# Both halves' recurrence roots under one Sqrt table, a regrouped start load, and new orders, in an eight-core sequence model

## The chip, the cores and the metric

The kernel runs on the eight cores of one Trainium2 chip, each core on one batch entry, without talking to the others. A core has TensorE (PE; PEld is its weight load), VectorE (DVE), ScalarE (ACT), GpSimd (POOL) and SyncE (SP), which here only issues DMAs. The time is that of the slowest core, in microseconds on the device. Everything is float32.

## The reference, cut to what matters

Four layers, each followed by a sum with its input and a layer norm. Per core, x is 256 x 256 (256 positions, 256 channels).

```python
def _L0_attn_ref(x, Wa, Wx, ba, bx, Lam):          # layer 1: gated recurrence
    r = sigmoid(x @ Wa.T + ba);  i = sigmoid(x @ Wx.T + bx)
    a = exp(-8 * softplus(-Lam) * r)
    u = sqrt(1 - a**2) * (i * x)
    # scan over positions: h = a * h + u
def _L0_ffn_ref(x, ...):                           # layer 2: 8 experts, hidden 128 to 512, top 2 of a router
    h = x @ down_w + down_b
    # out = sum of gate * (gelu(gelu(h * mask) @ w1 + b1) @ w2 + b2) + 0.1 * shared expert
    # out = out @ up_w + up_b + gelu(x) @ core_w + core_b
def _reference_tuple_inner(x, w_qkv, w_out, decay): # layer 3: linear attention, decayed scans of k and k*v
    # out = q * scan(k * v) / sum(q * scan(k)) @ w_out, q and k through elu + 1
def _L1_ffn_ref(x, W1, W2, W3):                    # layer 4
    # (fwht(silu(x @ W1.T) * (x @ W3.T))) @ W2.T
x = layernorm(x + layer(x))                        # four times
```

With s the decay step, a = exp(-s), the square root is sqrt(1 - a^2). Before, it is taken of (1 + a^2) tanh(s), which equals 1 - a^2. Since tanh(s/2) = (1 - a)/(1 + a), it is also (1 + a) sqrt(tanh(s/2)).

## The kernel before, in words

The 256 positions of a core are two halves of 128, h = 0 and 1, and every step exists once for each half. The halves are staggered: while half 0 is in layer 2, half 1 still finishes layer 1, and so on. Every engine has one list of steps, written out by hand at the end of its block (TensorE from line 516, ScalarE from 748, VectorE from 1116), and executes it strictly in that order; a step waits for the semaphores of the steps that feed it and of those that free its PSUM bank.

Layer 1, in names: gate_products (L282) gives r and i of a half in two column blocks each; gate (L685) takes their tanh; decay_step (L852) makes s; tanhs (L678, L679) makes a and tanh(s); square and gate_w (L835, L841) make 1 - a^2 on VectorE; root (L689) is its square root; gated_x (L846), step_input (L861), scans (L871) and states (L876) end in y = x + state. Exp and Tanh share a table of ScalarE, Sqrt has another, Gelu and Tanh share a third; a change of table is an ACT_TABLE_LOAD.

Then turn_y (L342) transposes y, ln1 (L880 to L882, and POOL's L1226 for the power) and ln1_end (L886) normalize it to x1, to_channels (L348) turns it back, down (L355) and h_act (L708, gelu_h) feed the experts. first(h, t) (L392) and second(h, t) (L417) are the two matmuls of hidden tile t (21 a half, experts of 4, 4, 3, 3, 2, 2, 1, 1 tiles and the shared one); hidden (L717) is the Gelu between them; combine (L952, L954, L950) weighs an expert's output by its gate into the mixture and frees one of two output banks; idle (L330) is the output of the experts that are not chosen, which depends on biases only. The Walsh-Hadamard transform of layer 4 is moved into its weights: hadamard (L303), had_copy (L665), unfold (L1066) and butterflies (L1077). keep_warm (L289) are matmuls without use. Layer 3 is qkv (L458), the Exp of keys and queries (L736), scans on VectorE, denominators (L466), turn_inverses (L472), attention_out (L487); layer 4 is ff_first (L500), ffn on ScalarE and VectorE (L745, L1010, L1014), ff_second (L512). All of SP's loads are in one queue: vectors, x0 with WA, WX, x1 with the constants, then eleven weight pieces.

## Time and profile before

| | us |
|---|---|
| median of 3 runs (lowest to highest) | 89.15 (88.81 to 89.79) |
| profiled execution | 89.51 |
| its span, slowest core (others) | 87.7 (85.7 to 87.5) |
| busy in the span: PE, PEld, DVE, ACT, POOL | 78.4, 67.8, 58.1, 39.6, 9.1 |
| table loads of ScalarE | 7 of 1.283 |

TensorE is busy for 89% of the span and VectorE for 66%; the share of the chain of waits that lies on TensorE is 63%. Of forty slices of 2.2 us, TensorE is below nine tenths in five of the first ten, and then only in those at 48 and 55 us and at the very end. The transfers of the weights keep the DMA engines busy until about 31 us.

### The profile page before, as it was taken

Reading aid. Unit: us, or ns where it says so; the run is one execution under the profiler, and the core shown is the slowest. Engines: PE = TensorE matmul, PEld = TensorE weight load, DVE = VectorE, ACT = ScalarE, POOL = GpSimd, SP = SyncE. Lnnn points to the kernel's source line nnn. Section 1 sums busy time; section 2 is a strip of 40 time slices with the busy share of each in tenths; the row PEclk is TensorE's granted clock in tenths of the full one; section 3 lists DMA queues with packets and bytes.
Section 4 is the critical chain, followed back from the end, with each engine's and each line's share of the span. In section 5 each row is a group of like instructions: output and inputs, shape, how many; then the busy total and the mean of one; then the engine's idle time right before and its main releaser. Section 6 shows DMA issues by size and latency. Waiting matters only on the chain.

```text
span 87.7 us, 1602 instructions; the slowest of 8 cores (85.7 to 87.7 us)
## 1 busy us (share of the span) xinstructions
PE 78.4 (89%) x560; PEld 67.8 (77%) x560; DVE 58.1 (66%) x203; ACT 39.6 (45%) x112; POOL 9.1 (10%) x24
## 2 busy tenths in 40 slices
PE   5938995998999999999999799799999999999920
PEld 3718972456789999998997597599998969999900
DVE  0470268998999695866978769175998472529650
ACT  6201499599718763889960110314323021312710
POOL 6000002300300200002000332020003020001000
PEclk9999999999999999999999999999999999999999
DMA  0899999999999810000000000000000000000011
GB/s 7 116 247 307 271 307 326 312 324 325 364 318 321 332 49 0 7 0 0 0 0 0 0 0 7 0 4 0 0 0 0 0 0 7 0 0 0 0 60 60
DMA packets 2473, 8.93 MB, mean 102 GB/s; under 512 B 409, under 2 KB 674, under 8 KB 2082
## 3 DMA queue, kind: packets, MB, share of 16 engines
q1 hardware_dynamic: 2466, 8.84, 32.6%
q8 instruction: 4, 0.07, 0.3%
q14 instruction: 3, 0.02, 0.1%
HBM read 8.57 MB, written 0.26 MB: 101 GB/s over the span
## 4 chain that ended last, share of the span: by engine, by line
PE 63%; ACT 12%; DVE 11%; DMA 6%; issue 2%; POOL 1%; SPq 0%; DVEq 0%
PE bank L500 15%; PE bank L417 9%; PE bank L392 8%; DMA weights_sb<-in_start 6%; PE bank L512 6%; PE bank L458 3%; ACT L689 3%; PE bank L282 3%; PE bank L487 2%; PE bank L303 2%; PE bank L435 2%; ACT L736 1%; ACT L669 1%; PE bank L444 1%; PE bank L330 1%
## 5 line engine op out<-in xcount | busy, mean ns | idle before, releaser
L500 PEld LDWEIGHTS bank<-x_turned,weights_sb 128*128 128x128 f32 x128 | 15.3, 192 | 0.4
L500 PE MATMUL bank<-x_turned,weights_sb 128*128 128x128 f32 x128 | 15.6, 275 | 0.0
L717 ACT ACTIVATE expert_hidden<-bank,vectors_sb 128x128 f32<-128x128 f32 x42 | 13.2, 374 | 5.3 <-PE bank L392 5.1
L417 PE MATMUL bank<-weights_sb,expert_hidden 128*128 128x128 f32 x80 | 12.8, 281 | 0.7 <-DVE mixture L954 0.5
L392 PE MATMUL bank<-gelu_h,weights_sb 128*128 128x128 f32 x84 | 13.1, 279 | 0.2 <-ACT gelu_h L708 0.2
L417 PEld LDWEIGHTS bank<-weights_sb,expert_hidden 128*128 128x128 f32 x80 | 10.6, 191 | 1.7 <-issue 1.6
L392 PEld LDWEIGHTS bank<-gelu_h,weights_sb 128*128 128x128 f32 x84 | 11.2, 191 | 0.7 <-ACT gelu_h L708 0.4
L745 ACT ACTIVATE expert_hidden<-bank 128x128 f32<-128x128 f32 x16 | 4.3, 278 | 14.5 <-PE bank L500 14.4
L289 PE MATMUL bank<-warm 128*128 128x128 f32 (+1 forms) x24 | 7.8, 485 | 0.9 <-DVE warm L1085 0.9
L512 PE MATMUL bank<-weights_sb,expert_hidden 128*128 128x256 f32 x32 | 8.5, 383 | 0.1
L1010 DVE SCALAR_TENSOR_TENSOR expert_hidden<-expert_hidden,bank 128x128 f32<-128x128 f32 x16 | 4.5, 279 | 5.6 <-ACT expert_hidden L745 5.6
L1226 POOL TENSOR_TENSOR ln_rstd<-ln_rstd,neg_half 128x1 f32<-128x1 f32 x7 | 4.0, 567 | 37.6 <-DVE ln_rstd L882 37.6
L289 PEld LDWEIGHTS bank<-warm 128*128 128x128 f32 x24 | 5.1, 284 | 2.9 <-issue 2.0
L282 PE MATMUL bank<-weights_sb 128*128 128x128 f32 x32 | 5.0, 319 | 1.7 <-DMA weights_sb<-in_start 1.7
L954 DVE SCALAR_TENSOR_TENSOR mixture<-bank,gates_tok,mixture 128x128 f32<-128x128 f32 x14 | 4.9, 350 | 2.1 <-PE bank L417 1.4
L282 PEld LDWEIGHTS bank<-weights_sb 128*128 128x128 f32 x32 | 4.7, 232 | 2.0 <-DMA weights_sb<-in_start 2.0
L512 PEld LDWEIGHTS bank<-weights_sb,expert_hidden 128*128 128x128 f32 x32 | 5.4, 191 | 0.8 <-DVE expert_hidden L1014 0.3
L458 PE MATMUL bank<-x_turned,weights_sb 128*128 128x128 f32 x48 | 6.0, 277 | 0.0
L458 PEld LDWEIGHTS bank<-x_turned,weights_sb 128*128 128x128 f32 x48 | 5.6, 192 | 0.1
L1014 DVE TENSOR_TENSOR expert_hidden<-bank,expert_hidden 128x128 f32<-128x128 f32 x16 | 4.7, 291 | 0.5
L669 ACT ACT_TABLE_LOAD x3 | 3.8, 1283 | 0.8 <-PEq L1312 0.7
L665 ACT ACTIVATE x_turned<-bank 128x256 f32<-128x256 f32 x4 | 1.5, 383 | 5.8 <-PE bank L348 5.8
(153 smaller groups left out, 111.6 us busy)
## 6 DMA issues: line engine op xcount, KB each, us to landing
weights_sb<-in_weights SPq DMA_DIRECT2D x3, 1024.0 KB, 19.9
weights_sb<-in_weights SPq DMA_DIRECT2D x4, 512.0 KB, 10.2
weights_sb<-in_weights SPq DMA_DIRECT2D x2, 768.0 KB, 14.8
weights_sb<-in_start SPq DMA_DIRECT2D x1, 400.0 KB, 6.7
weights_sb<-in_start SPq DMA_DIRECT2D x1, 384.0 KB, 5.6
weights_sb<-in_weights SPq DMA_DIRECT2D x1, 384.0 KB, 15.6
weights_sb<-in_weights SPq DMA_DIRECT2D x1, 264.0 KB, 10.1
weights_sb<-in_start SPq DMA_DIRECT2D x1, 256.0 KB, 5.7
```

What stands on the lines that cost most here:

```text
L282: last = pe.matmul(gate_out(h, g, c), w[:, col:col + P], x[h][:, kt, :], start=kt == 0, stop=kt == CT - 1)
L289: pe.matmul(outs[1][:, 0:width], warm[:].broadcast_to([P, P]), warm[:].broadcast_to([P, width]), start=True, stop=True)
L392: pe.matmul(first_bank[n][:, 0:P], w[:, col:col + P], h_gelu[h][:], start=True, stop=True).then_inc(hid_z[h].sem, 1)
L417: last = pe.matmul(outs[n % 2][:, 0:L], hid[h][:, t, :], w[:, EW2[e] + j * P:EW2[e] + (j + 1) * P], start=j == 0, stop=j == HID[e] // P - 1)
L458: last = pe.matmul(bk[:, c * P:(c + 1) * P], w[:, col:col + P], x2_t[h][:, kt, :], start=kt == 0, stop=kt == CT - 1)
L500: last = pe.matmul(in_ring(h, j)[:, g * P:(g + 1) * P], w[:, col:col + P], x3_t[h][:, kt, :], start=kt == 0, stop=kt == CT - 1)
L512: last = pe.matmul(ff_out[h][:, 0:D], ff_hid[h][:, j, :], w[:, W2 + j * D:W2 + (j + 1) * D], start=j == 0, stop=j == FT - 1)
L669: act.activation(ser[:, 4, 0:1], of[:, :], function).then_inc(table_loaded.sem, 1)
L717: act.activation(hid[h][:, t, :], first_bank[h * NT + t][:, 0:P], ACT.Gelu, bias=b).then_inc(hid_ready[h].sem, 1)
L954: ins = dve.scalar_tensor_tensor(out=mix[h][:], in0=bk, scalar=gate_tok[h][:, ORDER[o]:ORDER[o] + 1], in1=mix[h][:], op0=ALU.mult, op1=ALU ...
L1010: dve.scalar_tensor_tensor(out=t_, in0=t_, scalar=1.0, in1=in_ring(h, j)[:, 0:P], op0=ALU.add, op1=ALU.mult).then_inc(ff_silu[h].sem, 1)
L1014: dve.tensor_tensor(ff_hid[h][:, j, :], in_ring(h, j)[:, P:2 * P], ff_t[h][:, j, :], ALU.mult).then_inc(ff_ready[h].sem, 1)
```

## The change

The root is taken of tanh(s/2), and (1 + a) is multiplied into the gated x: weight(h) replaces square(h) and gate_w(h) on VectorE, and root(h) waits for ScalarE's own tanh alone. On ScalarE both roots now stand behind the gates r of both halves, so that one Sqrt load serves both. The start load is cut into x0 with the first half of WA, the second half of WA, WX with x1, and the constants. The third hidden tile goes to output bank 1 instead of ring bank 2, the sum of the idle experts to bank 7 instead of bank 4. shared_tenth on POOL follows the first rstd. Every engine's list is in a new order.

```diff
-        idle_bank = outs[1]
+        idle_bank = turn[1]
-        first_bank = [ring[n % 3] if n < MORE else (ring + outs)[(n - MORE) % 5] for n in range(HALVES * NT)]
+        first_bank = [(outs[1] if n == 2 else ring[n % 3]) if n < MORE else (ring + outs)[(n - MORE) % 5] for n in range(HALVES * NT)]
...
-            load_start(X0, WX, x0_wa_loaded)
-            load_start(WX, X1_COLS, wx_loaded)
-            load_start(X1_COLS, START_COLS, x1_cst_loaded)
+            load_start(X0, WA + CT * P, x0_wa_loaded)
+            load_start(WA + CT * P, WX, wa_loaded)
+            load_start(WX, CST, wx_x1_loaded)
+            load_start(CST, START_COLS, cst_loaded)
...
                 for c in range(CT):
+                    if h == 0 and g == 0 and c == 1:
+                        keep_warm(2, P)
+                        pe.wait_ge(wa_loaded.sem, 16)
...
             def tanhs(h):
                 act.wait_ge(s_ready[h].sem, s_ready[h].nth(CT - 1))
+                act.activation(th_a[:, :, at(h)], step_s[:, :, at(h)], ACT.Tanh, scale=0.5).then_inc(a_tanh[h].sem, 1)
                 act.activation(decay_a[:, :, at(h)], step_s[:, :, at(h)], ACT.Exp, scale=-1.0).then_inc(a_exp[h].sem, 1)
-                act.activation(th_a[:, :, at(h)], step_s[:, :, at(h)], ACT.Tanh).then_inc(a_tanh[h].sem, 1)
...
             def root(h):
-                act.wait_ge(a_w[h].sem, a_w[h].nth())
-                act.activation(root_a[:, :, at(h)], sq_a[:, :, at(h)], ACT.Sqrt).then_inc(a_root[h].sem, 1)
+                act.wait_ge(a_tanh[h].sem, a_tanh[h].nth())
+                act.activation(root_a[:, :, at(h)], th_a[:, :, at(h)], ACT.Sqrt).then_inc(a_root[h].sem, 1)
...
-            def square(h):
+            def weight(h):
                 dve.wait_ge(a_exp[h].sem, a_exp[h].nth())
-                dve.tensor_tensor(sq_a[:, :, at(h)], decay_a[:, :, at(h)], decay_a[:, :, at(h)], ALU.mult).then_inc(a_sq[h].sem, 1)
-
-            def gate_w(h):
-                dve.wait_ge(a_sq[h].sem, a_sq[h].nth())
-                dve.wait_ge(a_tanh[h].sem, a_tanh[h].nth())
-                dve.scalar_tensor_tensor(out=sq_a[:, :, at(h)], in0=sq_a[:, :, at(h)], scalar=1.0, in1=th_a[:, :, at(h)], op0=ALU.add, op1=ALU.mult)\
-                    .then_inc(a_w[h].sem, 1)
+                dve.wait_ge(gx_ready[h].sem, gx_ready[h].nth())
+                dve.scalar_tensor_tensor(out=weighted[:, :, at(h)], in0=decay_a[:, :, at(h)], scalar=1.0, in1=gated[:, :, at(h)], op0=ALU.add, op1=ALU.mult)\
+                    .then_inc(weighted_ready[h].sem, 1)
...
             gate(0, 0, 0)
             gate(0, 0, 1)
+            tanhs(0)
             gate(0, 1, 0)
-            tanhs(0)
             gate(0, 1, 1)
-            root(0)
             gate(1, 0, 0)
             gate(1, 0, 1)
+            tanhs(1)
+            root(0)
+            root(1)
             had_copy(0)
```

In the pieces of the order below, bank0 to bank7 are the PSUM banks and 128x2x128 are both channel blocks of a half. On ScalarE, from the first r tanh (tanh_r) of half 0 to the Gelu table, before:

```order
L685 ACTIVATE tanh_r<-bank1,half_gate_bias 128x128
L685 ACTIVATE tanh_i<-bank2,half_gate_bias 128x128
L678 ACTIVATE decay_a<-decay_step 128x2x128
L679 ACTIVATE tanh_a<-decay_step 128x2x128
L685 ACTIVATE tanh_i<-bank3,half_gate_bias 128x128
L689 ACT_TABLE_LOAD
L689 ACTIVATE root_a<-square_a 128x2x128
L685 ACT_TABLE_LOAD
L685 ACTIVATE tanh_r<-bank7,half_gate_bias 128x128 x2
L665 ACTIVATE hadamard_half_0<-bank0 128x512
L678 ACTIVATE decay_a<-decay_step 128x2x128
L679 ACTIVATE tanh_a<-decay_step 128x2x128
```

and now:

```order
L695 ACTIVATE tanh_r<-bank1,half_gate_bias 128x128
L688 ACTIVATE tanh_half_step<-decay_step 128x2x128
L689 ACTIVATE decay_a<-decay_step 128x2x128
L695 ACTIVATE tanh_i<-bank2,half_gate_bias 128x128
L695 ACTIVATE tanh_i<-bank3,half_gate_bias 128x128
L695 ACTIVATE tanh_r<-bank7,half_gate_bias 128x128 x2
L688 ACTIVATE tanh_half_step<-decay_step 128x2x128
L689 ACTIVATE decay_a<-decay_step 128x2x128
L699 ACT_TABLE_LOAD
L699 ACTIVATE root_a<-tanh_half_step 128x2x128 x2
L675 ACTIVATE hadamard_half_0<-bank0 128x512
L679 ACT_TABLE_LOAD
```

The first root moved behind the r gates and the step activations of half 1; two of the three loads around the roots are gone, and the Gelu load follows the first Hadamard copy. On VectorE, from the state's sum of half 0 to the turned x1, before:

```order
L876 TENSOR_TENSOR x_plus_state<-state,weights_sb 128x2x128
L852 TENSOR_SCALAR decay_step<-tanh_r,four_softplus 128x128 x2
L880 BN_STATS ln_stats_0<-bank6 128x6
L881 BN_AGGR ln_mean_var_0<-ln_stats_0 128x2
L882 TENSOR_SCALAR ln_rstd_0<-ln_mean_var_0 128x1
L835 TENSOR_TENSOR square_a<-decay_a 128x2x128
L1066 TENSOR_TENSOR weights_sb<-hadamard_half_0,bank1 128x512
L841 SCALAR_TENSOR_TENSOR square_a<-square_a,tanh_a 128x2x128
L1066 TENSOR_TENSOR weights_sb<-hadamard_half_0,bank1 128x512
L886 TENSOR_SCALAR x1_tok_0<-bank6,ln_mean_var_0,ln_rstd_0 128x256
L1066 TENSOR_TENSOR weights_sb<-hadamard_half_1,bank3 128x512 x2
L856 COPY x1_turned_0<-bank6 128x256
```

and now:

```order
L881 TENSOR_TENSOR x_plus_state<-state,weights_sb 128x2x128
L1071 TENSOR_TENSOR weights_sb<-hadamard_half_0,bank1 128x512
L885 BN_STATS ln_stats_0<-bank6 128x6
L886 BN_AGGR ln_mean_var_0<-ln_stats_0 128x2
L887 TENSOR_SCALAR ln_rstd_0<-ln_mean_var_0 128x1
L1114 COPY bias_up_core<-bank4 128x256
L891 TENSOR_SCALAR x1_tok_0<-bank6,ln_mean_var_0,ln_rstd_0 128x256
L1071 TENSOR_TENSOR weights_sb<-hadamard_half_0,bank1 128x512
L861 COPY x1_turned_0<-bank6 128x256
L1071 TENSOR_TENSOR weights_sb<-hadamard_half_1,bank3 128x512 x2
```

Between the statistics and x1 stand now one copy of a bias instead of two unfolds and two steps of half 1's root; one unfold moved ahead of the statistics. On TensorE, from the denominators of half 0's attention to the first product of layer 4, before:

```order
L466 MATMUL bank<-weights_sb,q_k 128x128 x2
L417 MATMUL bank<-weights_sb,expert_hidden 128x128 x3
L472 MATMUL bank<-weights_sb,inverse_wide 128x128 x2
L417 MATMUL bank<-weights_sb,expert_hidden 128x128 x5
L487 MATMUL bank<-weights_sb,attn_turned 128x256 x2
L426 MATMUL bank<-weights_sb,one_less_gates 128x128
L417 MATMUL bank<-weights_sb,expert_hidden 128x128 x3
L435 MATMUL bank<-weights_sb,gelu_x_turned 128x256 x2
L417 MATMUL bank<-weights_sb,expert_hidden 128x128
```

and now:

```order
L475 MATMUL bank<-weights_sb,q_k 128x128 x2
L426 MATMUL bank<-weights_sb,expert_hidden 128x128 x5
L481 MATMUL bank<-weights_sb,inverse_wide 128x128 x2
L444 MATMUL bank<-weights_sb,gelu_x_turned 128x256 x2
L426 MATMUL bank<-weights_sb,expert_hidden 128x128 x3
L496 MATMUL bank<-weights_sb,attn_turned 128x256 x2
L435 MATMUL bank<-weights_sb,one_less_gates 128x128
L426 MATMUL bank<-weights_sb,expert_hidden 128x128 x4
```

core(1) (L435, now L444) moved from behind the attention's output to ahead of it.

## Rows read from the trace of the kernel before

**Rows 1.** The page's first line.

```profile
span 87.7 us, 1602 instructions; the slowest of 8 cores (85.7 to 87.7 us)
```

**Rows 2.** Windows: stretch, length, each engine's busy us (count), granted clock, DMA share, GB/s.

```profile
7.50:8.50 1.00, 1.00 (x7) 1.00 (x7) 0.00 (x0) 0.35 (x1) 0.00 (x0) 1.00 1.06 340
...
25.00:39.00 14.00, 14.00 (x115) 13.43 (x114) 10.90 (x42) 9.37 (x32) 0.55 (x1) 1.00 0.41 142
```

**Rows 3.** The page's DMA issues: count, KB each, us to landing.

```profile
weights_sb<-in_start SPq DMA_DIRECT2D x1, 384.0 KB, 5.6
...
weights_sb<-in_start SPq DMA_DIRECT2D x1, 256.0 KB, 5.7
```

**Rows 4.** Timeline of the gates: start, us, engine, line, operation, count, idle before.

```profile
6.82 2.08 PE L282 MATMUL bank<-weights_sb 128*128 128x128 f32 x8 [1.70 <-DMA weights_sb<-in_start]
...
8.94 0.37 ACT L685 ACTIVATE tanh_r<-bank,half_gate_bias 128x128 f32<-128x128 f32 x1 [0.42 <-PE bank L282]
...
9.41 0.29 DVE L852 TENSOR_SCALAR decay_step<-tanh_r,four_softplus 128x128 f32<-128x128 f32 x1 [0.47 <-ACT tanh_r L685]
...
9.54 2.91 PE L282 MATMUL bank<-weights_sb 128*128 128x128 f32 x24
...
10.53 0.41 ACT L678 ACTIVATE decay_a<-decay_step 128x256 f32<-128x256 f32 x1
10.83 0.41 ACT L679 ACTIVATE tanh_a<-decay_step 128x256 f32<-128x256 f32 x1
...
11.96 0.42 DVE L846 SCALAR_TENSOR_TENSOR gated_x<-tanh_i,weights_sb 128x256 f32<-128x256 f32 x1
...
15.01 0.55 DVE L852 TENSOR_SCALAR decay_step<-tanh_r,four_softplus 128x128 f32<-128x128 f32 x2
```

**Rows 5.** Chain of waits to the experts: start, us, what.

```profile
11.51 1.28 ACT L689
...
12.81 0.42 ACT root_a L689
...
14.49 0.44 DVE x_plus_state L876
...
17.84 1.28 ACT L689
```

**Rows 6.** Timeline from the first statistics to the first expert.

```profile
16.43 0.68 POOL L1226 TENSOR_TENSOR ln_rstd<-ln_rstd,neg_half 128x1 f32<-128x1 f32 x1 [1.64 <-DVE ln_rstd L882]
...
17.53 0.68 DVE L1066 TENSOR_TENSOR weights_sb<-hadamard_half,bank 128x512 f32<-128x512 f32 x1
...
17.88 1.47 PE L289 MATMUL bank<-warm 128*128 128x512 f32 x6
...
18.12 0.54 DVE L886 TENSOR_SCALAR x_tok<-bank,ln_mean_var,ln_rstd 128x256 f32<-128x256 f32 x1
...
21.63 1.43 PE L392 MATMUL bank<-gelu_h,weights_sb 128*128 128x128 f32 x8 [0.17 <-ACT gelu_h L708]
```

**Rows 7.** VectorE's timeline, second half's state and a butterfly.

```profile
26.64 0.42 DVE L876 TENSOR_TENSOR x_plus_state<-state,weights_sb 128x256 f32<-128x256 f32 x1
...
27.85 1.22 DVE L1077 TENSOR_TENSOR w_sums<-weights_sb 128x1024 f32<-128x1024 f32 x1
```

**Rows 8.** ScalarE's timeline, the experts' last run and the Exp load.

```profile
39.16 3.63 ACT L717 ACTIVATE expert_hidden<-bank,vectors_sb 128x128 f32<-128x128 f32 x13 [0.23 <-PE bank L392]
...
43.15 1.28 ACT L736 ACT_TABLE_LOAD   x1
```

**Rows 9.** TensorE's waits on the mixture: us in total, times, longest.

```profile
PE bank L417 <- DVE mixture L954: 0.5, 1, 0.5
PE bank L444 <- ACT mixture_turned L665: 0.4, 1, 0.4
...
PE bank L440 <- DVE mixture L950: 0.2, 1, 0.2
```

**Rows 10.** Chain of waits, second half's layer 4.

```profile
72.75 3.57 PE bank L500 x32
```

More of the change, by code:

```diff
@@ L568, in _ @@
             second(0, 13)
-            first(0, 18)
-            down(1)
-            second(0, 16)
-            second(0, 15)
-            second(0, 17)
             logits(1)
@@ L815, in _ @@
             ffn(0, 4)
-            ffn(0, 5)
             widen(1)
-            ffn(0, 6)
-            ffn(0, 7)
+            for i in range(5, 8):
+                ffn(0, i)
             turned(1, X3)
@@ L1118, in _ @@
             decay_step(0, 1)
-            square(0)
-            gate_w(0)
+            gated_x(0)
             router_bias()
-            gated_x(0)
+            weight(0)
+            decay_step(1, 0)
+            decay_step(1, 1)
             step_input(0)
@@ L1155, in _ @@
             butterflies(1, 0)
-            for i in range(3, 6):
-                combine(0, i)
+            combine(0, 3)
+            butterflies(1, 1)
+            combine(0, 4)
             routing(1, 0)
+            combine(0, 5)
             combine(0, 6)
```

253 lines of the change are left out of this document (130 added, 123 removed).

## The prediction, written before the changed kernel ran

> **What bounds the kernel now.** I began with the page's first line: the slowest core spans 87.7 us [rows 1]. The profiled execution took 89.51, so 1.81 lie around the span, and the median shown, 89.15, is 0.36 below this execution. I form differences against this execution and put them on the median. Next came the table of windows: from 25 to 39 us TensorE is busy for all 14 us [rows 2]. A core that starts its experts later therefore ends later by as much, and the time is made of three things: when the first expert matmul starts, how often TensorE waits after it, and a tail that the change leaves alone. Third, the chain of waits for the start: table load, root, scan, second load [rows 5]. Fourth, the timeline between the first state and the first expert, where the reader is to see that TensorE, VectorE and ScalarE each hold the chain up for a while with work that is not on it [rows 6]. Last, TensorE's own waits and ScalarE's rows behind the experts [rows 8, 9].
>
> **The start up to the roots.** The first transfer shrinks from 384 KB to 256 KB; a 256 KB piece in the same stretch took 5.7 us and the 384 KB one 5.6 [rows 3]. So size alone may buy nothing; scaled by bytes it would be 3.7 us, 1.9 earlier. I take 0.7 earlier, nearer the row with the same size, since the old 256 KB piece stood second in the queue and this one stands first. The gain is spent at once: eight gate rows took 1.87 us up to the warm rows behind them (6.82 to 8.69), 0.23 a row, and now four warm rows (0.9 us) stand between the two column blocks. The second r tanh thus stays near 8.94 [rows 4]; bounds 0.9 earlier and 0.3 later. The extra start transfer puts one more issue ahead of the weights on SP's queue; the Hadamard products that want them have over 1 us of slack before the state is there, so nothing.
>
> The first root was at 12.81, behind its table load at 11.51 [rows 5]. Now it waits for the second half too. From the second r tanh: its decay step is done at 9.70; two step activations and two i tanhs follow at 0.30 each, so the last ends near 11.0; then on VectorE gated_x 0.42, weighted_x 0.42 and the two decay steps of the second half 0.55, to 12.45; on ScalarE two step activations to 13.2, the load 1.28, to 14.5 [rows 4, 5]. **The first root comes 1.7 us later.** Step input, scan and sum are unchanged, so the state that stood at 14.93 (14.49 + 0.44) [rows 5] stands near 16.6. The two operations removed from VectorE (square, product) are replaced by one; the 2 x 1.28 us of loads removed are time ScalarE gets behind the roots.
>
> **From the state to the first expert.** Before, this took 21.63 - 14.93 = 6.7 us, of which these were avoidable [rows 6]: the normalization was ready when POOL ended at 17.11, but VectorE stood in an unfold until it began at 18.12 (1.0); x1 was ready at 18.66 (18.12 + 0.54) and TensorE was in warm rows to about 19.2 (17.88 + 1.47 less the last row's drain; 0.5); the copy of x1 then waited for two unfolds (0.1); gelu_h waited for the load and one tanh on ScalarE, and TensorE for gelu_h (0.2). In the new order all four go: warm rows stand before the bias product, the Gelu load is done near 17.2, one unfold is left ahead of the copy (0.15 late). 6.7 - 1.8 + 0.15 = 5.0, and 16.6 + 5.0 = 21.6 less a rounding: **first expert at 21.5 to 21.6, no change to 0.1 earlier.**
>
> **First half's experts, to 28 us.** TensorE now turns the second half's state already here, after core and second tile 2; it is there at 26.2 by its work alone. The state was ready at 27.06 (26.64 + 0.42) [rows 7] and is ready near 27.0 now: bias_copy has left the routing, weighted_x has entered it. So TensorE waits 0.6 there and 0.3 in small pieces. Before, its rows from 21.63 to 28 make 5.5 us at 0.11 each, so it waited 0.9 too: **0**, bounds -0.4 and +0.5.
>
> **28 to 45 us.** Both first butterflies (1.22 each [rows 7]) and then both second ones now lie between the first half's combines. Each frees an output bank, so second tile 19 and the mixture wait for them; I count 0.25 net at the turn of the mixture. ScalarE then runs its hidden tiles at 3.63 / 13 = 0.28 each without a gap until the Exp load [rows 8]. It does so again, with g1(1), 0.3 as other 256-wide activations [rows 4], inside the run and the mixture's copy later: the load moves from 43.15 to about 43.65. **+0.5 at the keys**, of which 0.25 is the mixture's.
>
> **45 to 58 us.** TensorE's waits on the mixture, plain or turned, were 0.5, 0.4 and 0.2 [rows 9]. The new order has six second tiles ahead of the values, core(1) in the gap where the inverses are awaited, and ff_first(0, 0) between the turned mixture and its product. It fills the last two waits (0.6) and loses the cover that core(1) gave second tile 19 (0.2): **-0.4**.
>
> **58 us to the end.** attention_out(1) now has ff_first(0, 7) (eight rows of 0.11) and three second products (six rows, twice as wide) behind it, 2.2 us, to cover the last norm of x3. The first norm took 18.66 - 14.93 less its 1.0, some 2.7 with its transposes; this one needs about 2.4, and VectorE has one gate product more before it: **+0.3**. From 72.75 on the chain is TensorE without gaps [rows 10], and the same products are left in either order: 0.
>
> Sum: -0.05 + 0 + 0.5 - 0.4 + 0.3 = +0.35 with the rounding of each step about 0.2. I shade it to +0.15, because my chains add every wait in full while some overlap. **Forecast 89.3 us, no change.**
>
> **The rivals.**
>
> *A, the waits go and nothing takes their place.* If ScalarE keeps pace (its freed 2.57 us come before the first expert, so it enters the run with nothing waiting), the +0.5 at the keys does not arise, nor the +0.3 at the end, and the three waits of [rows 9], 1.1 us, go. 89.15 - 1.1 = 88.05. For it: every wait in those rows is on the mixture, and the new order puts work in front of two of them. Against it: VectorE's butterflies are pushed into the same combines. Chance 0.29.
>
> *B, the later root stays.* Slower. One place: the unfold that now stands ahead of the first norm's statistics waits for had_copy, which is behind both roots on ScalarE. If the second r products or the second decay steps come 0.6 later than I count, the statistics start behind that unfold and not beside it, and only the 0.5 of warm rows and the 0.2 on ScalarE are recovered of the 1.7: +1.0, 90.2, up to 90.9 with the whole 1.7. It decides when gelu_h begins after 22.2. For it: the chain is now one long line through three engines twice. Against it: the 1.0 that VectorE wasted behind the norm is there to be had [rows 6]. Chance 0.13.
>
> *C, the array slows down.* TensorE has little to do from 15.2 (Hadamard done) to 21.6: two state rows, warm rows, the bias product, some 2.2 us of work where before it was busy to 19.2. Its rows at the start went at 0.23 us each and later, under the same granted clock of 1.00 [rows 2], at 2.91 / 24 = 0.12 [rows 4]: the lower and the upper of the two levels. It rose only behind 2 us of gate rows that followed an idle stretch. If it falls again, down, logits and three first tiles (14 rows) take 0.11 more each, 1.5, of which the 0.6 wait for the second state hides a part: +0.9 on the sum, 90.2 to 90.5. Against it: the longest pause of the upper level in this trace, 0.9 us before the state, had no such effect, but the new ones are 1.5. Chance 0.09. The Trainium skill (TensorE: Matmul & The Clock Gate, What's actually happening) says the half rate is the default, released by activity and returning after idleness. By that rule this rival is real; the trace agrees that a pause was followed by the slow rows at the start, and no run here shows a fall from the upper level.
>
> *D, the loads come off the chain whole.* Two of seven loads go, 2 x 1.28 = 2.57 us, and one of them, at 17.84, is in the chain of waits [rows 5]. If the roots were not later, the first expert would start 2.57 earlier: 86.6. Against it: the first root now needs the second half's gates. Chance 0.03. The Trainium skill (ScalarE: Activation LUTs, What ACT_TABLE_LOAD costs) asks to group calls by table, and prices a switch at 2.66 us with a drain. By that price 5.3 us would go, 83.8. The trace does not agree on the drain: the root starts 0.02 us after its load ends [rows 5].
>
> *E, the change does not do what it says.* The order of instructions has five loads in place of seven, so this could only be a wait that I missed; 89.2, chance 0.03.
>
> **How the numbers follow.** About 1% is what a measurement of this kernel can tell from no change: under 88.3 is faster, over 90.0 slower. The forecast has 0.43, and its own range is 88.4 to 90.2 (the bounds of the start and of the stretch to 28 us taken half each way): faster 0.03, same 0.35, slower 0.05. A gives faster 0.24, same 0.05. B slower 0.11, same 0.02. C slower 0.08, same 0.01. D faster 0.03. E same 0.03. Together faster 0.30, same 0.46, slower 0.24. The range goes from A's 88.05 less 0.25 to B's and C's 90.5: 87.8 to 90.5 leaves out D, the ends of A, B and C, some 0.17.
>
> **What would show it.** In the new profile: the Sqrt load starts near 13.2 and the state's sum ends near 16.6; if the load starts after 13.8, B. x1's norm follows POOL within 0.1 us. The first expert starts at 21.3 to 21.8. TensorE waits once, about 0.6, for the second half's state near 26.5. Matmul rows between 20 and 23 us are spaced 0.11 and not 0.22; otherwise C. The Exp load starts at 43.4 to 43.9; before 43.0 speaks for A. What makes the prediction wrong most easily is the start: the cores' landings differ, and if the smaller first transfer lands over 1.2 us earlier while the array is already at its upper level, everything shifts left by that.

## The result, and the profile after

The changed kernel takes **93.46 us** (median of 4 runs, 92.45 to 93.67) against 89.16 for the kernel before: ratio 1.048 [1.042, 1.054]. It is slower, by more than the range of the prediction reached. The ratios in this document leave disturbed runs out, so they need not be the quotient of the medians shown.

The page of the changed kernel, its first line and three rows of its forty slices (2.26 us each, busy tenths; PEclk is the granted clock):

```profile
span 90.6 us, 1593 instructions; the slowest of 8 cores (87.7 to 90.6 us)
...
PE   5996989569999999989899995999999989999920
...
DVE  0471608897981899985729857456597870873550
...
PEclk9999999995559999999999999999999999999999
```

Against [rows 1] the span is 2.9 longer, and so is this execution (92.45 against 89.51). The 5s of the last row are new: from about 20 to 27 us TensorE ran at half its clock. Two cores of the same execution, by span and mean granted clock:

```profile
core 3: 90.6 us, clock 0.962
core 4: 87.7 us, clock 0.989
```

The windows (stretch, length, busy us and count of PE, PEld, DVE, ACT, POOL, granted clock, DMA share, GB/s) of core 3:

```profile
17.00:18.00 1.00, 0.13 (x1) 0.00 (x0) 0.75 (x2) 0.23 (x1) 0.83 (x2) 1.00 1.09 358
18.00:19.00 1.00, 0.44 (x2) 0.20 (x2) 1.00 (x3) 0.00 (x0) 0.92 (x2) 1.00 0.98 326
19.00:21.60 2.60, 2.28 (x13) 2.20 (x14) 2.15 (x8) 0.61 (x3) 0.06 (x1) 0.72 0.97 308
21.60:25.00 3.40, 3.40 (x26) 2.54 (x25) 3.12 (x16) 1.05 (x4) 0.00 (x0) 0.50 0.98 335
25.00:28.00 3.00, 3.00 (x33) 2.38 (x33) 1.77 (x8) 1.11 (x4) 0.00 (x0) 0.68 1.02 330
```

and the window from 20 to 25 us of core 4, on which the clock stayed up:

```profile
20.00:25.00 5.00, 4.99 (x64) 3.96 (x64) 4.46 (x22) 2.44 (x10) 0.00 (x0) 1.00 1.00 340
```

0.50 is the lower of the two levels, 1.2 GHz. On core 3 TensorE issued 26 matmuls in 3.4 us there. It fell on seven of the eight cores, between 18.0 and 20.1 us, and stayed down for 3.4 us on five of them and for 6.8 us on cores 3 and 5. This execution is the fastest of the four; in the other three the slowest core's mean clock was 0.934 or 0.935, against 0.962 here. What TensorE did before it fell is in core 3's timeline (start, us, engine, line, operation, count, idle before and its releaser):

```profile
15.65 0.41 PE L346 MATMUL bank<-weights_sb,x_plus_state 128*128 128x128 f32 x2
15.89 0.61 PE L293 MATMUL bank<-warm 128*128 128x128 f32 x4
16.43 0.69 PE L298 MATMUL bank<-bias_part,ones 2*128 2x256 f32 x2
18.27 0.44 PE L352 MATMUL bank<-weights_sb,x_tok 128*128 128x128 f32 x2 [1.14 <-DVE x_tok L891]
19.32 0.68 PE L359 MATMUL bank<-x_turned,weights_sb 128*128 128x128 f32 x4 [0.61 <-DVE x_turned L861]
19.84 0.80 PE L368 MATMUL bank<-weights_sb,x_turned 128*128 128x128 f32 x4
20.46 1.65 PE L398 MATMUL bank<-gelu_h,weights_sb 128*128 128x128 f32 x6
```

TensorE was never idle for longer than 1.14 us there. Where the kernel before has three Hadamard products and a run of warm rows (the row at 17.88 in [rows 6]) between the state and x1, here stand two warm rows, the bias product and two pauses: the Hadamard products have moved ahead of the state, and the 512-wide warm product behind them is gone.

ScalarE loads five tables in place of seven, as the code says. The start up to there was earlier than forecast. Core 3, its TensorE, ScalarE, VectorE and POOL, answering [rows 4 to 6], and the first transfer, answering [rows 3]:

```profile
7.04 0.37 ACT L695 ACTIVATE tanh_r<-bank,half_gate_bias 128x128 f32<-128x128 f32 x1 [0.89 <-PE bank L286]
...
8.21 2.94 PE L286 MATMUL bank<-weights_sb 128*128 128x128 f32 x24 [0.76 <-DMA weights_sb<-in_start]
...
12.10 1.28 ACT L699 ACT_TABLE_LOAD   x1
13.39 0.72 ACT L699 ACTIVATE root_a<-tanh_half_step 128x256 f32<-128x256 f32 x2
...
15.08 0.42 DVE L881 TENSOR_TENSOR x_plus_state<-state,weights_sb 128x256 f32<-128x256 f32 x1
...
17.09 0.55 POOL L1230 TENSOR_TENSOR ln_rstd<-ln_rstd,neg_half 128x1 f32<-128x1 f32 x1 [14.67 <-DVE ln_rstd L887]
17.67 0.54 DVE L891 TENSOR_SCALAR x_tok<-bank,ln_mean_var,ln_rstd 128x256 f32<-128x256 f32 x1
...
45.59 1.28 ACT L746 ACT_TABLE_LOAD   x1
...
weights_sb<-in_start SPq DMA_DIRECT2D x1, 256.0 KB, 3.3
```

TensorE's waits (us in total, times, longest), answering [rows 9]:

```profile
PE bank L352 <- DVE x_tok L891: 1.4, 2, 1.1
PE bank L426 <- DVE mixture L959: 1.0, 1, 1.0
...
PE bank L359 <- DVE x_turned L861: 0.6, 1, 0.6
...
PE bank L449 <- DVE mixture L955: 0.2, 1, 0.2
```

Cut by four places of TensorE's timeline (the state's transposes, the first expert, the keys' first matmul, the end of the last product), the time goes like this, in us:

| | state at | to first expert | to the keys | to the last product |
|---|---|---|---|---|
| before, slowest core | 15.06 | 6.57 | 20.85 | 41.32 |
| after, core 3 | 15.65 | 4.81 | 24.47 | 41.76 |
| after, core 4 (clock up) | 15.40 | 4.81 | 21.85 | 41.69 |

So core 3 gains 1.2 up to its first expert and loses 4.1 behind it: 2.6 with the clock, about 1.4 without.

### The profile page after: what moved, and what is told of

It reads as the page before. It is cut to its first block, busy times and chain, and to the rows that moved or that the text cites. A ratio compares the mean times of both kernels' runs of the same rounds, so it can differ in the third digit from the quotient of the medians.

```text
span 90.6 us, 1593 instructions; the slowest of 8 cores (87.7 to 90.6 us)
## 1 busy us (share of the span) xinstructions
PE 80.4 (89%) x558; PEld 69.0 (76%) x558; DVE 57.1 (63%) x201; ACT 37.6 (42%) x110; POOL 8.9 (10%) x24
## 4 chain that ended last, share of the span: by engine, by line
PE 57%; DVE 17%; ACT 10%; DMA 7%; issue 3%; SPq 1%; POOL 1%; DVEq 0%; POOLq 0%
PE bank L509 15%; PE bank L426 8%; PE bank L398 7%; DMA weights_sb<-in_start 7%; PE bank L521 6%; ACT expert_hidden L727 4%; PE bank L467 3%; PE bank L334 3%; DVE mixture L959 2%; PE bank L444 2%; DVE weights_sb L1071 1%; DVE ln_stats L885 1%; ACT L746 1%; ACT L699 1%; PE bank L368 1%
## 5 line engine op out<-in xcount | busy, mean ns | idle before, releaser
L509 PEld LDWEIGHTS bank<-x_turned,weights_sb 128*128 128x128 f32 x128 | 15.7, 192 | 1.0 <-ACT x_turned L675 0.6
L509 PE MATMUL bank<-x_turned,weights_sb 128*128 128x128 f32 x128 | 16.3, 276 | 0.0
L426 PE MATMUL bank<-weights_sb,expert_hidden 128*128 128x128 f32 x80 | 13.5, 288 | 1.1 <-DVE mixture L959 1.0
L398 PE MATMUL bank<-gelu_h,weights_sb 128*128 128x128 f32 x84 | 13.9, 295 | 0.0
L398 PEld LDWEIGHTS bank<-gelu_h,weights_sb 128*128 128x128 f32 x84 | 12.3, 209 | 0.2
L755 ACT ACTIVATE expert_hidden<-bank 128x128 f32<-128x128 f32 x16 | 4.5, 278 | 14.9 <-PE bank L509 14.8
L293 PE MATMUL bank<-warm 128*128 128x128 f32 (+1 forms) x22 | 6.1, 433 | 0.9 <-DVE warm L1090 0.9
L467 PEld LDWEIGHTS bank<-x_turned,weights_sb 128*128 128x128 f32 x48 | 5.9, 191 | 0.9 <-ACT x_turned L675 0.4
L467 PE MATMUL bank<-x_turned,weights_sb 128*128 128x128 f32 x48 | 6.4, 279 | 0.2
L293 PEld LDWEIGHTS bank<-warm 128*128 128x128 f32 x22 | 4.5, 279 | 1.9 <-issue 1.0
L307 PE MATMUL bank<-weights_sb 128*128 128x512 f32 x8 | 4.0, 618 | 0.6 <-DMA weights_sb<-in_weights 0.6
```

Of the source, the lines that this page charges most:

```text
L293: pe.matmul(outs[1][:, 0:width], warm[:].broadcast_to([P, P]), warm[:].broadcast_to([P, width]), start=True, stop=True)
L398: pe.matmul(first_bank[n][:, 0:P], w[:, col:col + P], h_gelu[h][:], start=True, stop=True).then_inc(hid_z[h].sem, 1)
L426: last = pe.matmul(outs[n % 2][:, 0:L], hid[h][:, t, :], w[:, EW2[e] + j * P:EW2[e] + (j + 1) * P], start=j == 0, stop=j == HID[e] // P - 1)
L467: last = pe.matmul(bk[:, c * P:(c + 1) * P], w[:, col:col + P], x2_t[h][:, kt, :], start=kt == 0, stop=kt == CT - 1)
L509: last = pe.matmul(in_ring(h, j)[:, g * P:(g + 1) * P], w[:, col:col + P], x3_t[h][:, kt, :], start=kt == 0, stop=kt == CT - 1)
L755: act.activation(ff_t[h][:, j, :], in_ring(h, j)[:, 0:P], ACT.Tanh, scale=0.5).then_inc(ff_tanh[h].sem, 1)
```

## Experiments on the clock

**Warm work in the two pauses.** `fill` writes products of the warm tile into a bank that is free until the logits (bank 7).

```diff
             output_bias()
+            fill(2)
             to_channels(0, x1_tok, x1_ready, x1_turn)
+            fill(1)
             down(0)
```

> The changed kernel with three extra 512-wide warm products (0.43 us each at the upper clock level) in TensorE's two pauses between the bias product and down: two ahead of x1's transposes, one ahead of down. They lie inside the pauses of 1.14 and 0.61 us and touch nothing on the chain. Theory 1 (the sparse stretch before the first expert lets the clock fall, and the slow stretch costs the time): the granted clock stays 1.00 behind 18 us on all cores, first expert at 20.2 to 20.6 as in the undisturbed core 4, time 88.5 to 89.8 (that core's span of 87.7 plus 1.8). Theory 2 (the new orders behind the first expert are slow by themselves, the clock only a small part): over 91.5 even if the clock holds.

91.06 us (90.72 to 91.57), ratio 1.026 [1.013, 1.038]. The clock stays up behind 18 us on every core. The time misses my 88.5 to 89.8: a 512-wide product takes 0.86, not 0.43 (the trace shows each product as two matmuls), so the first expert came 5.36 behind the state, 0.55 late; and I had taken core 4's span for the slowest core's.

**The same in pieces that fit.** Five rows of 128 columns in place of the two products ahead of x1's transposes, three in place of the one ahead of down (x10 and x6 in the trace).

> As the first run, but the warm work comes in 128-wide products (0.22 us each): five ahead of x1's transposes, three ahead of down, 1.1 and 0.66 us in pauses that last 1.4 and 0.83 from the end of the matmul before to the next start. The first run's 512-wide products took 0.86 each, twice what I had reckoned, and put the first expert 0.55 later (5.36 us behind the state's transposes, 4.81 in the undisturbed core 4 of the changed kernel). Theory 1 (clock): still 1.00, first expert 4.8 to 4.9 behind the state's transposes, time 0.5 below the first run, 90.3 to 90.7. If the small rows do not hold the clock: over 91.5.

**90.46 us** (89.90 to 90.62), ratio 1.011 [1.005, 1.017]. Core 1's timeline of TensorE, and its window behind:

```profile
16.38 0.69 PE L303 MATMUL bank<-bias_part,ones 2*128 2x256 f32 x2
17.00 1.38 PE L298 MATMUL bank<-warm 128*128 128x128 f32 x10
18.22 0.43 PE L357 MATMUL bank<-weights_sb,x_tok 128*128 128x128 f32 x2
18.48 0.83 PE L298 MATMUL bank<-warm 128*128 128x128 f32 x6
19.26 0.68 PE L364 MATMUL bank<-x_turned,weights_sb 128*128 128x128 f32 x4
...
20.00:25.00 5.00, 4.99 (x65) 3.99 (x64) 4.46 (x22) 2.63 (x10) 0.00 (x0) 1.00 1.00 340
```

Eight useless rows, which nothing waits for, give 3.0 us of the 4.3 back: 93.46 to 90.46. The first expert stands 4.81 behind the state, as without them. This is the first part of the cause, and the larger one.

**One pause alone.** Only the five rows, or only the three.

> The changed kernel with the five 128-wide warm rows ahead of x1's transposes alone; the pauses ahead of down and of the first expert stay empty. If the first, longer pause is what lets the clock fall: as with both, 90.2 to 90.8, granted clock 1.00 on all cores. If any pause of 0.6 us there is enough, or both together decide: a fall on some cores behind down, 91.5 to 93.

> The changed kernel with the three 128-wide warm rows ahead of down alone; the 1.14 us ahead of x1's transposes stay empty. In the changed kernel the clock fell within 1 us of x1's transposes on most cores, before down. If that first pause decides: the fall stays on most cores, 92.5 to 93.6. If both pauses only add up: 91 to 92.5, on few cores.

The first: 90.76 us (ratio 1.019 [1.015, 1.023]). The granted clock stays at 1.00 on all eight cores behind 18 us, as expected; six cores take the times they take with both pauses filled, two are 0.2 to 0.3 later at the keys. The second: 91.34 (1.027 [1.021, 1.032]); on cores 3, 4 and 7 the first expert came 5.5 to 5.8 us behind the state and the mean clock was 0.97 to 0.98, the other five were as with both. The first pause, the longer one, matters most, but three rows in the shorter one already keep five cores up; I had expected less of them.

**Real work in the sparse stretch.** The second pair of Hadamard products behind the state's transposes, in place of ahead of them.

```diff
-            for i in range(4):
-                hadamard(i)
+            hadamard(0)
+            hadamard(1)
             turn_y(0)
+            hadamard(2)
+            hadamard(3)
             keep_warm(2, P)
```

> The changed kernel with the second pair of Hadamard products (2 x 0.9 us) moved behind the transposes of the state, so that real work in place of warm rows lies in the first half of the sparse stretch; the pauses ahead of x1's transposes and ahead of down get shorter or stay. Theory 1: the clock falls on fewer cores or later, 88.5 to 91. If it falls as before on seven cores: 92 to 93.5, and then the pauses right before the first expert decide and not the work some 2 us ahead of them. Theory 2: no effect, 93.

95.33 us, ratio 1.073 [1.056, 1.089]: worse than the change itself, and outside what I expected. The pair had been TensorE's work ahead of the state; without it there is a pause of 1.4 to 2.8 us there, and the clock fell on seven cores, on five of them around the end of this pause. Core 0:

```profile
15.44 0.41 PE L346 MATMUL bank<-weights_sb,x_plus_state 128*128 128x128 f32 x2 [2.15 <-DVE x_plus_state L883]
15.69 3.04 PE L307 MATMUL bank<-weights_sb 128*128 128x512 f32 x4
```

The two products, which take 1.88 on the core whose clock stayed up (core 6), took 3.04 and held x1 up; on core 0 its transposes came 5.8 behind those of the state. The work only moved the sparse stretch, to a place where the chain ran through it.

**The same made in the kernel before.** Only its TensorE order at this place becomes the changed one, and its warm rows there go.

```diff
-            keep_warm(1)
-            hadamard(0)
-            turn_y(0)
-            for i in range(1, 4):
+            for i in range(4):
                 hadamard(i)
-            keep_warm(1)
+            turn_y(0)
             keep_warm(2, P)
-            to_channels(0, x1_tok, x1_ready, x1_turn)
             output_bias()
+            to_channels(0, x1_tok, x1_ready, x1_turn)
```

> The kernel before with only the changed kernel's TensorE order at this place: all four Hadamard products ahead of the transposes of the state, two warm rows and the bias product behind them, and none of the warm rows that stood ahead of x1's transposes. Everything behind the first expert, the roots and the transfers are the old ones. Theory 1: the clock falls to 0.50 behind x1's transposes on several cores and the time rises to 90.5 to 93. Theory 2: clock 1.00, and 88.5 to 89.7 (the bias product comes off the chain, the transposes of the state come up to 0.7 later).

91.64 us, ratio 1.033 [1.021, 1.044]. Core 0's windows:

```profile
17.00:19.00 2.00, 0.44 (x2) 0.20 (x2) 2.00 (x5) 1.63 (x2) 0.00 (x0) 1.00 1.03 338
19.00:21.00 2.00, 0.95 (x4) 0.98 (x5) 2.00 (x3) 0.53 (x3) 0.00 (x0) 0.58 0.96 334
21.00:23.00 2.00, 2.00 (x12) 2.00 (x11) 0.80 (x5) 1.38 (x6) 0.00 (x0) 0.50 1.04 337
```

The clock fell on all eight cores, with the old roots, transfers and orders behind. So the sparse stretch does it, and nothing else of the change is needed.

## Experiments on the rest

With the clock up, 1.1 us of the 4.3 were left. The cores agree to 0.05 on the time from the first expert to the last product: 63.55 us, where the slowest core before has 62.17.

**core(1) back** behind second tile 18, where the kernel before has it (on the first run's kernel).

> The first run's kernel (warm products in the pauses) with core(1) back behind second tile 18 of the second half, as in the kernel before. The changed kernel's TensorE idles 0.97 us there for the mixture. Theory: core(1) (0.45 us or more) fills that pause and nothing waits for it in its new place, so 0.3 to 0.7 us less than the first run. Rival: the pause only moves to where the inverses were awaited, same time within 0.2 us.

91.10 us against 91.06, and 63.56 from the first expert to the last product: the rival. What TensorE waits for there is the mixture on VectorE, and core(1) only moves the pause.

**Old orders behind the new start**, all of them, only from 58 us on, and only up to the keys. They are the order tables' rows of the change, taken back, on TensorE, ScalarE and VectorE. The new banks of the third hidden tile and of the idle sum stay in these and all later runs, so what they cost is not shown.

> The fine warm rows with the changed kernel's start, and from the first half's experts on the orders of the kernel before on TensorE, ScalarE and VectorE. Between the first expert and the last product the kernel before takes 62.15 us, the changed kernel at full clock 63.54 (core 4), the first run 63.55. Theory 1b (what the clock leaves is the new orders): 62.1 to 62.5 there, and 1.1 to 1.4 less than the fine warm rows alone, some 89.2. Rival (the new start, with its second root and unfolds behind it, makes VectorE late for any order): 63.2 to 63.6 there, no gain.

> The fine warm rows, with the old orders only from the transposes of the first half's x3 on (58 us to the end). By the stalls of TensorE in the first run against the kernel before, this stretch holds 0.77 us of the 1.4: 0.6 to 0.8 less than the fine warm rows alone. Rival: the norm of the second half's x3 comes late by its own chain, and the old order meets the same wait; within 0.2.

> The fine warm rows, with the old orders only from the first half's sixth expert tile up to its keys (25 to 43 us). By the stalls this stretch holds 0.5 to 0.9 us of the 1.4. Theory: so much less at the keys, and at the end as well. Rival: it is gained at the keys and given back at the second half's mixture near 54 us, where TensorE waits for VectorE's combines anyway (1.1 us in the first run); time within 0.2 of the fine warm rows.

| | median (ratio) | to the keys | to the last product |
|---|---|---|---|
| new orders, fine warm rows | 90.46 (1.011) | 21.85 | 41.70 |
| old orders | 90.41 (1.010) | 21.89 | 41.32 |
| old end | 91.27 (1.021) | 21.85 | 41.32 |
| old up to the keys | 91.02 (1.014) | 21.89 | 41.70 |

The new orders cost 0.4 behind the keys, half of what I had read from the stalls. Up to the keys the old orders are no faster than the new: my split of the 1.4 by stalls was wrong there. The medians scatter by more than the orders change, since single cores start late (shown in the part on the start); the two right columns, read on cores at full clock, are the ones to compare. And the old end has a miss of its own. With the new place of core(1) and without the first product of layer 4 between the mixture's two steps, TensorE has little to do from 52 to 56 us, and on core 4 the clock fell there (windows):

```profile
55.00:56.00 1.00, 0.47 (x3) 0.26 (x3) 0.13 (x1) 0.66 (x2) 0.00 (x0) 1.00 0.00 0
56.00:57.00 1.00, 1.00 (x5) 0.89 (x6) 0.12 (x1) 0.00 (x0) 0.00 (x0) 0.63 0.00 0
57.00:59.00 2.00, 2.00 (x11) 2.00 (x11) 1.24 (x5) 0.28 (x1) 0.55 (x1) 0.50 0.01 4
```

That core took 64.70 from first expert to last product, the seven others 63.14 to 63.18.

**Why the old orders do not help up to the keys.** The old orders made TensorE wait for the routing of the idle sum's bank, and for a hidden tile. Three versions with one wait taken away in each: the routing ahead of a butterfly; then also two hidden tiles ahead of the gate's tanh on ScalarE; then also all four butterflies out of VectorE's way.

```diff
+            routing(0, 0)
             butterflies(0, 0)
-            routing(0, 0)
```

> The kernel with the old orders of the experiment before, with one swap on VectorE: the first part of the first half's routing ahead of the butterfly of 1.23 us, not behind it. With the old orders the idle sum's first rows waited 0.4 us (0.63 with the drain) for that routing, since the sum now lies in the bank that held the logits, and ScalarE's tanh of the gate and the sixth hidden tile behind it came late (0.56): 1.2 us in all, in 63.2 from the first expert to the last product. Theory: the bank of the idle sum ties TensorE to VectorE's order, and with the swap both waits go: 62.1 to 62.5, and 0.7 to 1.1 below the old orders unswapped. Rival: VectorE is simply full between 18 and 30 us, the butterfly then delays the second half's state by as much, 63.0 to 63.3.

```diff
+            hidden(0, 5)
+            hidden(0, 6)
             route_gate(0)
             idle_copy()
-            hidden(0, 5)
-            hidden(0, 6)
```

> The kernel with the old orders and the first routing part ahead of the butterfly, with one swap on ScalarE: the sixth and seventh hidden tile ahead of the tanh of the gate and the copy of the idle sum, not behind them. There TensorE waited 1.08 us at 26.0 for the sixth hidden tile, which stood on ScalarE behind the gate's tanh, which waited for VectorE's routing. Theory 4 (neither VectorE's amount of work nor the start, but single instructions queued behind a later one: the old orders, made for experts that start 6.6 us behind the state, meet experts that start 4.8 behind it): 62.2 to 62.5 from the first expert to the last product, 20.9 to 21.1 to the keys, and 0.7 to 1.0 below that kernel, 89.2 to 89.8. Rival (the stretch is bound some 26.7 us behind the state whatever the queue): 63.0 to 63.3.

```diff
             routing(0, 0)
-            butterflies(0, 0)
...
             ln1_end(1)
+            butterflies(0, 0)
...
```

> The kernel of the ScalarE swap (old orders behind the new start), with all four butterflies of 1.22 us out of VectorE's way: the first two behind the second half's norm, the last two in its idle time ahead of the keys and behind the second mixture. With the butterfly ahead of the second half's state, TensorE waited 0.33 us for that state, 0.57 behind the turned gates and 0.26 for x1. Theory 5 (in the old orders it is VectorE's work between the two states that holds TensorE; in the new ones it was not): these 1.2 us go, 62.2 to 62.5 from the first expert to the last product, 20.9 to 21.2 to the keys, 89.0 to 89.5. Rival (some 26.7 us from the state's transposes to the keys whatever VectorE does): 63.0 to 63.3, and 90.2.

90.39 (1.015 [1.007, 1.023]), 90.26 (1.007 [1.002, 1.011]) and 90.21 us (1.017 [1.005, 1.029]); from the first expert to the last product 63.29, 63.27 and 63.39. That is the rival's number each time, within 0.1. TensorE's largest wait up to the keys (core 1), version by version:

```profile
PE bank L403 <- ACT expert_hidden L732: 0.9, 1, 0.9
```

```profile
PE bank L431 <- ACT expert_hidden L732: 0.4, 1, 0.4
```

```profile
PE bank L431 <- DVE mixture L968: 0.8, 1, 0.8
```

The wait that was named went, and another came. Theories 4 and 5 fall.

**The new orders with less on VectorE.** Two butterflies into idle time, with the new orders and with the old ones from the keys on; then routing parts behind the last combine.

```diff
-            butterflies(1, 0)
...
-            butterflies(1, 1)
...
+            butterflies(1, 0)
             keys(0)
...
             combine(1, 8)
+            butterflies(1, 1)
```

> The fine warm rows with the changed kernel's orders, and two butterflies of 1.22 us each moved on VectorE from between the first half's combines (31.5 and 33.0) into idle time of its own: one to 43.1, where it waits 1.55 us for the keys' Exp, one to 55.1, where it waits 1.87. Old and new orders alike took 21.85 to 22.0 us from the first expert to the keys (20.85 in the kernel before), and 26.7 from the state's transposes whichever order stood there. Theory 3 (VectorE, busy for 14.8 us of the 16 from 18 to 34, bounds this stretch; the start gave TensorE its experts earlier but took no work off VectorE): the keys come 0.5 to 1.0 earlier, 20.9 to 21.4, and the time is 0.4 to 1.0 lower, 89.4 to 90.0. Rival (the second half's state and its routing bound it, not the butterflies): 21.7 to 21.9, no change.

> As the run beside it, and from the keys on the old orders on TensorE, ScalarE and VectorE. From the keys to the last product the kernel before takes 41.3 us, the new orders 41.7; and the old place of core(1) keeps TensorE busy between second tile 18 and the mixture, where with the new place and the old end the clock fell again on single cores. Theory: 62.2 to 62.7 from the first expert to the last product, 88.5 to 89.2, level with or up to 0.8% under the kernel before. Rival (what is gained at the keys is given back at the second half's mixture, on VectorE again): 63.0 to 63.3, 89.6 to 90.2.

91.06 us (1.016 [1.011, 1.020]) and 90.66 (1.012 [1.009, 1.015]); the keys 21.84 behind the first expert, where they were 21.85, though VectorE now stands idle (core 1, up to 44 us):

```profile
DVE mixture L966 <- PE bank L431: 2.2, 2, 1.1
```

Theory 3 falls too: VectorE was busy, but with work that held nothing up. From the keys on the old orders took 41.31, as expected, and that was all that was gained.

```diff
...
-            routing(1, 0)
...
-            routing(1, 1)
...
             combine(0, 8)
+            routing(1, 0)
+            routing(1, 1)
```

> The fine warm rows with the new orders, and on VectorE the first two parts of the second half's routing (0.6 us each) behind the first half's last combine, not between combines; on ScalarE the routing's tanh behind the copy of the turned mixture. In the fine warm rows' run second tile 19 waited 0.30 for the combine that frees its bank, and the mixture's transpose 0.27. Theory 4: both waits go, 0.4 to 0.6 earlier at the keys (21.3 to 21.5 from the first expert), 0.4 to 0.6 less time. Rival (those waits come from TensorE's own order, or the turned mixture and the keys wait by as much anyway): 21.7 to 21.9.

91.80 us, ratio 1.025 [1.019, 1.032]. Second tile 19's wait fell from 0.30 to 0.05 and the mixture's from 0.27 to 0.11, as this run's theory had it, but TensorE's rows themselves became longer; core 4's windows:

```profile
30.00:33.00 3.00, 3.00 (x29) 2.99 (x28) 2.90 (x6) 1.77 (x6) 0.00 (x0) 1.00 0.30 112
33.00:48.00 15.00, 14.62 (x103) 13.83 (x103) 10.07 (x40) 9.62 (x30) 0.55 (x1) 0.81 0.00 0
```

The keys came at 22.7 and not at 21.4. On this clock the run says nothing of the time that the order would give.

**The old first transfer**, 384 KB with both column blocks, on the kernel with the fine warm rows.

```diff
-            load_start(X0, WA + CT * P, x0_wa_loaded)
-            load_start(WA + CT * P, WX, wa_loaded)
+            load_start(X0, WX, x0_wa_loaded)
...
```

> The fine warm rows in both pauses, with X0 and both column blocks of the first gate matrix again in one transfer of 384 KB ahead of the second matrix, and no warm rows between the blocks. In the changed kernel the first 256 KB landed 3.3 us after its issue, where I had taken 5; the old 384 KB took 5.6. Theory (the smaller first transfer is what made the start earlier than forecast): the first r tanh comes 1 us later and the state's transposes 0.5 to 1.0 later, time 0.4 to 1.0 above the fine warm rows. Rival (the second gate matrix with x1, whose landing is untouched, sets the roots): within 0.2.

90.92 us, ratio 1.024 [1.016, 1.031]; the intervals of the two overlap by a little. The state's transposes stood at 14.24 to 16.73 over the eight cores, with the split transfer at 14.99 to 15.81: the split made some cores later and the slowest 0.9 earlier, and the slowest sets the time. The four late ones here (16.08 to 16.73) are those on which TensorE's clock rose only at 8.9 to 9.8 us; on the others it rose at 4.5 to 7.1.

## Why the prediction was wrong

**The step that failed is rival C, in its chance and in its price.** I wrote that the upper level would hold, since a pause of 0.9 us had done nothing in the trace of before, gave the fall 9 in 100 and priced it at 14 rows of 0.11 that end with the second half's state, +0.9. The fall came on seven cores. On the five where it lasted 3.4 us the price was about right: their keys came 27.5 to 27.7 us behind the state's transposes, core 4's 26.7. On cores 3 and 5 it lasted 6.8 us and cost 2.6 and 1.9, and the slowest core sets the time: with both pauses filled the median is 3.0 us lower (93.46 less 90.46). The pause I argued from, on core 1, lay between dense stretches; the change made a stretch from 15.65 to 20.46 us with little in it. Nor was it so that no run showed a fall from the upper level. On core 5 of the kernel before the clock rose at 4.1 us and was at 0.50 from 7.5 to 11.0, behind a pause of 2.15 us (a row of TensorE and a window):

```profile
6.86 1.48 PE L282 MATMUL bank<-weights_sb 128*128 128x128 f32 x8 [2.15 <-DMA weights_sb<-in_start]
...
8.00:9.00 1.00, 1.00 (x7) 1.00 (x7) 0.44 (x2) 0.41 (x2) 0.00 (x0) 0.50 0.95 291
```

The Trainium skill (TensorE: Matmul & The Clock Gate, What's actually happening) states that the half rate is the default and that activity releases it. The trace agrees on the activity, as eight rows of useless work held the upper level. It also shows that the clock can fall though TensorE never stands still for more than 1.14 us (core 3).

**The start: the mechanism right, two terms mis-sized.** From the state's sum to the first expert I reckoned 5.0; it took 4.96 (15.50 to 20.46, core 3), with x1's norm 0.03 behind POOL, as forecast. The state was forecast at 16.6; its sum ended at 15.50 (15.08 + 0.42) on core 3. The first transfer was one term: 3.3 us to landing, where I had taken it 0.7 earlier than 5.6, and the second r tanh at 7.04 in place of 8.94. The other was the way from that tanh to the state, 7.7 in the sum (8.94 to 16.6) and 8.46 here, as TensorE waited 0.76 for the second gate matrix. So the first expert came at 20.46 and not at 21.5: over 1 us that the sum lacked. This is the shift to the left that the prediction named last, and its condition, a clock already at the upper level, is half of it. I forecast from core 1, where the clock rose only at 9.7 us. (The windows show 1.00 ahead of the first change that a trace holds; there the spacing of the rows tells the level.) On cores 0, 1, 4 and 5 of the kernel before it rose for good at 9.4 to 11.0 us and the state's sum ended at 14.5 to 14.9; on the other four it rose at 4.2 to 6.9, and the sum ended at 12.7 to 13.0. Core 3 of the kernel before, against [rows 4, 5]:

```profile
5.99 1.16 PE L282 MATMUL bank<-weights_sb 128*128 128x128 f32 x8 [0.88 <-DMA weights_sb<-in_start]
...
12.31 0.43 DVE L876 TENSOR_TENSOR x_plus_state<-state,weights_sb 128x256 f32<-128x256 f32 x1
```

After the change the clock rose at 3.8 to 6.5 us on all eight cores, and the sum ended at 15.0 to 15.8. So between cores with an early clock the state comes 1.9 to 3.1 us later, more than the 1.7 of the forecast; the slowest core alone hides that. In eight of the experiments' profiled executions the slowest core is again one whose clock rose late, at 9.0 to 10.5 us, with its state's transposes at 16.2 to 17.1.

**To the keys: +0.5 in the sum, +1.0 measured** (21.85 against 20.85 at full clock). The Exp load at 45.59 on core 3 lies beyond the forecast 43.4 to 43.9 for the clock's sake; in the fine warm rows' kernel it starts 22.5 behind the first expert, where the kernel before has 21.5 [rows 6, 8]. What holds this stretch is not settled. At full clock and without the 512-wide products, with new and old orders and VectorE lightened or not, the keys came 26.6 to 26.9 us behind the state's transposes on nearly every core, 27.4 on the slowest of the kernel before; of the 1.76 us that the start gained behind the state, 0.5 to 0.8 arrived there. TensorE runs the same 192 matmuls there: it was busy for 20.74 of 20.85 us before (core 1) and for 21.23 of 21.85 with the fine warm rows (core 1), so both pauses and longer rows came in. Neither the butterflies, nor the order tables, nor one queued tile on ScalarE explains it alone; the new banks were not tried.

**From the keys on: -0.4 + 0.3 in the sum, +0.4 measured.** The -0.4 came, nearly: of the two waits that the first product of layer 4 was to fill, the 0.4 went and the 0.2 stayed, and the transposes of the first half's x3 start 17.4 us behind the keys (fine warm rows, core 1) against 16.9 before, with one first product of 0.9 more already done. core(1)'s lost cover, counted at 0.2, left a wait of 1.0 where [rows 9] had 0.5, and cost nothing, as the run with core(1) back shows. The term that was mis-sized is the last, +0.3: between these transposes and those of the second half's x3 (29.5 behind the keys, 29.0 before) some 0.7 was lost, and the old end took 0.4 back.

Without the clock the terms make -1.0 (slowest core's first expert, 20.62 against 21.63), +1.0 and +0.4: 0.4 more in the profiled executions (89.90 against 89.51) and 1.1 in the medians. The 0.4 is near the forecast's 0.15, but by terms that cancel, which is luck. Of the three waits that rival A counted on one went, one stayed and one doubled. B's sign, a Sqrt load after 13.8, did not come (12.10), and D did not happen.

None of the eighteen kernels beats the kernel before; the nearest is 1.007 [1.002, 1.011].

## What to carry to other kernels

Before taking warm work out, or gathering real work ahead of a wait, look at TensorE's busy share over the whole stretch that becomes sparse, not at its longest pause alone, and price a fall of the clock by how long the slow rows may last on the slowest core, not by the rows up to the next wait. Read the start on every core before forecasting from one. Warm rows in a pause cost nothing if they are cut small enough to end before the wait does. And a gain at the head of a chain that runs through several engines is worth what reaches the next common point: read it there, from one event to the next, before adding terms.

## What the runs showed of the hardware

- Whether the clock falls differs from core to core in one execution: seven of eight in the changed kernel's profiled execution, one of eight in the old end's run, three of eight with the shorter pause filled.
- In the kernel with the routing behind the combines the granted clock was 0.81, between the two levels, on the four cores of one die from about 33 to 40 us and on the four of the other to 48 or 49; the keys came 0.6 to 0.9 us later behind the first expert than with the fine warm rows alone. Its windows on core 0, of the first die, and, behind the dots, on core 4:

```profile
36.00:40.00 4.00, 3.90 (x27) 3.55 (x27) 3.02 (x17) 2.63 (x10) 0.00 (x0) 0.81 0.00 0
40.00:44.00 4.00, 3.39 (x28) 3.01 (x27) 2.89 (x14) 3.46 (x14) 0.55 (x1) 0.99 0.00 0
...
40.00:44.00 4.00, 3.71 (x26) 3.29 (x26) 2.50 (x13) 3.49 (x12) 0.55 (x1) 0.81 0.00 0
```

  The Trainium skill (TensorE: Matmul & The Clock Gate, Seeing it yourself) tells of a current limiter that takes a whole die to 13/16 of full clock, which is 0.81, under the load of its cores. The trace agrees in the level and in that a die's cores go together. No other run's page shows such a stretch, though the other kernels are as busy there, and no run here tells why this one does.
- A first transfer of 256 KB landed after 3.3 us, and 384 KB after 5.6 [rows 3], while a 256 KB piece that stood second in the queue took 5.7: the place in the queue, and not the size alone, set what I had read from it.
